# Rope attention: first loads issued during the projections, single PSUM banks, a new order plan

### Which function is being tuned?

```python
mod = (silu(c) @ wmod).reshape(6, 256)           # sa, ca, ga, sb, cb, gb
h = layernorm(x) * (1 + ca) + sa
q, k, v = (h @ w.T for w in (wq, wk, wv))        # 16 heads of 16
q, k = rope(q), rope(k)
scores = q @ k.T / 4                             # 2048 x 2048 per head
scores = where(later, -inf, scores)              # causal
attn = softmax(scores) @ v
x = x + ga * (attn @ wo.T)
# then a routed feed-forward, a decay attention (16 heads of 128), a ternary feed-forward
```

### What was edited?

A class `Stacks` now owns q, k, the values with their column of ones (`vg`) and the mask, from before the projections on. After each of the first three turns' stores, the same queue issues 24 loads of that turn's 512 columns for head groups 0 and 1; the last turn's 24 loads stand at the head of the attention. The fills of `vg` and the casts of the mask move to the first block of the projections. The PSUM is cut anew: the maxima get three single banks in rotation (one reduction per head, 640 where there were 320), the scores for the exponential four banks (three before). The values product could be cut in two, but with `HALF` equal to `GN` it stays whole, as before. Group 1's steps now run upward in `cq`. The loads of groups 2 and 3 are issued in eight parts, at successive values products. The order comes from a new greedy model.

```diff
+    def load(self, eng, parts_dram, side, g, at, done):
+        dst, parts = ((self.q, Q_PART), (self.k, K_PART))[side]
+        for j, which in enumerate(parts):
+            src = parts_dram[side, which, g * (HG * DK):(g + 1) * (HG * DK), at]\
+                .rearrange("(pair hh r) s -> hh r pair s", hh=2, r=DK)
+            for hh in range(2):
+                to = hh * 64 + j * DK
+                eng.dma_start(dst[to:to + DK, g % 2, :, at].bitcast(F32), src[hh]).then_inc(done, 16)
+
+    def load_chunk(self, eng, parts_dram, g, j):
+        for side in (1, 0):
+            self.load(eng, parts_dram, side, g, slice(j * GN, (j + 1) * GN), self.sem[f"g{g}c{j}"])
...
             def _(gp):
+                chain = Chain(gp, sem["pool"])
                 for hh in range(2):
-                    nc.gpsimd.memset(stacks[1][hh * 64 + 32:hh * 64 + 64].bitcast(F32), 1.0)
+                    chain.link(nc.gpsimd.memset(stacks.k[hh * 64 + 32:hh * 64 + 64].bitcast(F32), 1.0))
+                chain.link(nc.gpsimd.memset(stacks.vg[:], 0.0))
+                chain.link(nc.gpsimd.memset(stacks.vg[:, :, :, :, DK:DK + 1], 1.0))
+                gp.wait_ge(sem["mask"], 32)
+                chain.link(nc.gpsimd.tensor_copy(stacks.mask[:], mask_f[:]))
+                nc.gpsimd.tensor_copy(stacks.idm[:], idm_f[:])
...
             sp.wait_ge(sem["store"], 64)
+            if g < GROUPS - 1:
+                for head_group in range(2):
+                    stacks.load_chunk(sp, parts_dram, head_group, g)
...
-        with nc.Fori(1, GROUPS - 1) as g:
+        for g in range(1, GROUPS - 1):
...
+MB, SB = 3, 4
+HALF = GN
+BANKS = {"max": 2, "shift": 1, "turn": 1}
+STEPS = [(g, cq) for g in range(HGROUPS) for cq in (range(GROUPS) if g < HGROUPS - 1 else (3, 2, 1, 0))]
...
-STEPS = [(0, 0), (0, 1), (0, 2), (0, 3), (1, 3), (1, 2), (1, 1), (1, 0),
-         (2, 0), (2, 1), (2, 2), (2, 3), (3, 3), (3, 2), (3, 1), (3, 0)]
...
+    def urgency(self, kind, at):
+        if kind == "values":
+            return (0.0, 1.0, 0.5, 0.0, -1.0)[self.e // 2 - self.b]
+        return {"max": self.dve - at - 1.2, "exp": self.act - at - 0.8, "shift": -2.0, "turn": 1.0}[kind]
...
+            for _ in range(2):
+                self.dve = max(self.dve, self.pe + self.SEEN) + self.reduce(piece[3])
+                self.bank_taken(self.dve)
...
+            if kb and w > HALF and not self.half:
+                self.half = 1
+                self.order.append(("values", s, kb, 0))
+                self.pe = at + self.values(HALF)
+                return
...
+    plan = Plan(steps)
+    while plan.turned < len(steps):
+        plan.take_sums()
+        starts = plan.starts()
+        soon = min(starts.values()) + 0.15
+        at, kind = min(((at, kind) for kind, at in starts.items() if at <= soon),
+                       key=lambda x: plan.urgency(x[1], x[0]))
+        plan.take(kind, at)
+    return plan.order
...
+            due, at = [], {}
+            for n, entry in enumerate(order):
+                if entry[0] == "values" and entry[3]:
+                    s, kb = entry[1:3]
+                    gi, cq = steps[s]
+                    if s == last_step[gi] and kb == GT * (cq + 1) - 1 and gi + 2 < HGROUPS:
+                        due += [(gi + 2, side, q, s) for q in range(GROUPS) for side in (1, 0)]
+                    elif due:
+                        at[n] = due.pop(0)
+            return at
...
-                for j in range(GROUPS):
-                    load_side(sp, 1, 0, slice(j * GN, (j + 1) * GN), sem[first_loads[j]])
-                    if j == 0:
-                        sp.dma_start(mask_f[:], ins["mask"]).then_inc(sem["mask"], 16)
-                        sp.dma_start(idm_f[:], ins["halves"]).then_inc(sem["mask"], 16)
-                load_group(sp, 1)
-                for entry in order:
+                for head_group in range(2):
+                    stacks.load_chunk(sp, parts_dram, head_group, GROUPS - 1)
+                at_entry = next_loads()
+                for n, entry in enumerate(order):
...
-                    v.wait_ge(sem["pm"], n + 1)
-                    nc.vector.tensor_reduce(pm[:, s % 2, t, 2 * pr:2 * pr + 2, p], PM[at % 2][:, :, 0:w], AX.X,
-                                            ALU.max).then_inc(sem["red"], 1)
...
+                    for hh in range(2):
+                        v.wait_ge(sem["pm"], 2 * n + hh + 1)
+                        nc.vector.tensor_reduce(pm[:, s % 2, t, 2 * pr + hh, p:p + 1], PM[(at + hh) % MB][:, 0:w], AX.X,
+                                                ALU.max).then_inc(sem["red"], 1)
...
+                    out = [take_bank(pe, at + hh) for hh in range(2)]
                     for hh in range(2):
                         on = slice(hh * 64, hh * 64 + TERMS)
-                        last = nc.tensor.matmul(out[:, hh, 0:w], qst[on, gi % 2, pr, cq * GN + t * P:cq * GN + (t + 1) * P],
+                        last = nc.tensor.matmul(out[hh][:, 0:w], qst[on, gi % 2, pr, cq * GN + t * P:cq * GN + (t + 1) * P],
                                                 kst[on, gi % 2, pr, p * GN:p * GN + w], start=True, stop=(p < cq))
+                        if p < cq:
+                            last.then_inc(sem["pm"], 1)
...
-                        if e + hh >= 3:
-                            pe.wait_ge(sem["exp"], e + hh - 2)
+                        if e + hh >= SB:
+                            pe.wait_ge(sem["exp"], e + hh - SB + 1)
                         on = slice(hh * 64, hh * 64 + TERMS + 2)
-                        nc.tensor.matmul(ST[(e + hh) % 3][:, off:GN], kst[on, gi % 2, pr, kb * P:(kb + 1) * P],
+                        nc.tensor.matmul(ST[(e + hh) % SB][:, off:GN], kst[on, gi % 2, pr, kb * P:(kb + 1) * P],
...
+                    first = off + HALF if kb and GN - off > HALF else off
+                    on = slice(off, first) if half == 0 else slice(first, GN)
```

More of the change, by code:

```diff
@@ L256, in modulation, with __init__ @@
         sem.clear()
+class Stacks:
+    def __init__(self, nc, ctx):
+        sb = lambda n, s, dt: ctx.enter_context(nc.sbuf_tensor(n, s, dt))
+        self.q = sb("qst", [P, 2, HG // 2, S], F32R)
+        self.k = sb("kst", [P, 2, HG // 2, S], F32R)
+        self.vg = sb("vg", [P, 2, TILES, HG, VW], F32)
+        self.idm = sb("idm", [P, 2, P], BF16)
+        self.mask = sb("mask", [P, 2, P], BF16)
+        self.sem = Stage(nc, ctx, "rs", "mask", *[f"g{g}c{j}" for g in range(2) for j in range(GROUPS)])
+    def load(self, eng, parts_dram, side, g, at, done):
[9 more added lines that the diff above has]
+            self.load(eng, parts_dram, side, g, slice(j * GN, (j + 1) * GN), self.sem[f"g{g}c{j}"])
+CHUNK_LOADS = 16 * 2 * 2 * len(Q_PART)
 def rope_front(nc, bank, x, v_all, stacks, ident, eps, mods, parts_dram, ins):
@@ L273, in rope_front @@
         part = sb("part", [P, 4, 2, GN], F32R)
-        sem = Stage(nc, c, "rf", *LN_SEMS, "load", "qk", "v", "turned", "vcopy", "high", "parts", "store")
+        idm_f = sb("idm_f", [P, 2, P])
+        mask_f = sb("mask_f", [P, 2, P])
+        sem = Stage(nc, c, "rf", *LN_SEMS, "load", "mask", "qk", "v", "turned", "vcopy", "high", "parts", "store",
+                    "pool")
         heads = 2 * D // DK
@@ L438, in pieces @@
             for t in range(GT) for p in range(cq + 1) for pr in range(HG // 2)]
-def attention_order(steps):
[L450 to L564, removed]
@@ new lines, with __init__, width, bank_taken @@
+class Plan:
+    pair = staticmethod(lambda w: 0.012 + 0.437e-3 * w)
+    reduce = staticmethod(lambda w: 0.085 + 1.016e-3 * w)
+    exp = staticmethod(lambda w: 0.065 + 0.84e-3 * w)
+    values = staticmethod(lambda w: 0.09 + 1.66e-3 * w)
+    SWITCH, MASKS, SEEN, FREE, TURN, ROWS, CUT, LOAD = 0.1, 0.14, 0.2, 0.1, 0.5, 3.2, 1.0, 30.0
+    def __init__(self, steps):
+        self.steps = steps
+        self.blocks = [(s, kb) for s, (_, cq) in enumerate(steps) for kb in range(GT * (cq + 1))]
+        self.maxima = [(s, piece) for s, (_, cq) in enumerate(steps) for piece in pieces(cq)]
+        self.last_step = {g: s for s, (g, _) in enumerate(steps)}
+        self.order = []
+        self.pe = self.dve = self.act = 0.0
+        self.paired = False
+        self.m = self.e = self.b = self.half = self.shifted = self.summed = self.turned = 0
+        self.banks, self.exps, self.av, self.exped = [0.0] * MB, [0.0] * SB, [0.0] * NB, []
+        self.part, self.row, self.sum, self.group_done = {}, {}, {}, {}
+    def width(self, b):
+        s, kb = self.blocks[b]
+        return GN - max(0, kb - GT * self.steps[s][1]) * P
+    def bank_taken(self, until):
+        self.banks = self.banks[1:] + [until + self.FREE]
+    def starts(self):
+        out = {}
+        if self.m < len(self.maxima):
+            g = self.steps[self.maxima[self.m][0]][0]
+            if g < 2 or g - 2 in self.group_done:
+                out["max"] = max(self.banks[1], self.group_done[g - 2] + self.LOAD if g >= 2 else 0.0)
```

(176 more changed lines are left out.)

22 lines of the change are left out of this document (9 added, 13 removed).

### What does the profiler show before the change?

One profiled execution on the slowest core, in us unless ns is written; L12 is line 12 of the kernel. 1 busy time (PEld: TensorE's weight loads), 2 busy tenths in 40 slices (PEclk: granted clock), 3 DMA queues, 4 the chain that ended last, 5 costly groups with the idle time before them and its releaser, 6 DMA issues. The chain is left out here.

```text
span 1705.3 us, 24703 instructions
## 1 busy us (share of the span) xinstructions
PE 1483.9 (87%) x9408; PEld 1063.4 (62%) x9408; DVE 924.6 (54%) x1549; ACT 759.4 (45%) x1415; POOL 415.1 (24%) x377
## 2 busy tenths in 40 slices
PE   3844999999999997984899999999999999996697
PEld 1532443444344323552898889898989889886577
DVE  5743678868888301567253544535353535356554
ACT  1211455766676653323344444444343534442454
POOL 3010000101100001001243433334251525243233
PEclk7975678989999855996899999999999999998799
DMA  3257000600600000002000000000000000001100
GB/s 149 99 147 106 1 1 1 76 2 2 75 1 2 2 0 27 1 1 81 32 1 31 0 31 0 31 0 31 0 0 31 0 31 0 31 0 56 68 26 25
DMA packets 16498, 51.06 MB, mean 30 GB/s; under 512 B 3379, under 2 KB 4148, under 8 KB 13236
## 3 DMA queue, kind: packets, MB, share of 16 engines
q1 hardware_dynamic: 15284, 48.67, 11.0%
q10 hardware_dynamic: 1152, 1.57, 0.5%
HBM read 37.39 MB, written 12.58 MB: 29 GB/s over the span
## 5 line engine op out<-in xcount | busy, mean ns | idle before, releaser
L713 DVE TENSOR_REDUCE ra_pm<-psum 128x2 f32<-128x1024 f32 (+3 forms) x320 | 326.3, 1061 | 112.8 <-PE psum L792 69.3
L762 ACT ACTIVATE ra_prob<-psum 128x512 f32<-128x512 f32 (+3 forms) x640 | 297.8, 536 | 186.7 <-PE psum L813 184.9
L813 PE MATMUL psum<-qst,kst 50*128 50x512 f32 (+3 forms) x640 | 202.3, 500 | 34.6 <-DMA qst<-ra_srow 21.9
L813 PEld LDWEIGHTS psum<-qst,kst 50*128 50x128 f32 x640 | 95.9, 211 | 194.7 <-ACT ra_prob L762 132.6
L94 PE MATMUL psum<-h1h,da_wh 128*128 128x512 f32 x384 | 162.2, 422 | 25.3 <-PEq L70 25.3
L829 PE MATMUL psum<-ra_prob,ra_vg 128*32 128x512 f32 (+3 forms) x1280 | 177.6, 632 | 3.2 <-POOL ra_prob L691 2.4
L786 PE MATMUL psum<-kst,qst 48*128 48x512 f32 (+3 forms) x640 | 150.2, 461 | 29.3 <-DMA qst<-qk_parts 20.0
L95 PE MATMUL psum<-h1l,da_wh 128*128 128x512 f32 x384 | 153.4, 400 | 0.0
L96 PE MATMUL psum<-h1h,da_wl 128*128 128x512 f32 x384 | 153.2, 399 | 0.0
L1535 DVE TENSOR_SCALAR da_ktok<-psum,da_kbdec 128x512 f32<-128x512 f32 x64 | 48.1, 751 | 185.7 <-PE psum L1405 185.7
L786 PEld LDWEIGHTS psum<-kst,qst 48*128 48x128 f32 x640 | 72.2, 212 | 73.6 <-DVE ra_pm L713 38.0
(11 more groups left out here) (224 smaller groups left out, 3019.3 us busy)
## 6 DMA issues: line engine op xcount, KB each, us to landing
first_raw<-in_wpair SPq DMA_DIRECT2D x9, 1024.0 KB, 4.8
qk_parts<-rf_part SPq DMA_DIRECT2D x16, 512.0 KB, 4.0
qst<-qk_parts SPq DMA_DIRECT2D x18, 256.0 KB, 11.2
kst<-qk_parts SPq DMA_DIRECT2D x18, 256.0 KB, 22.0
mod_wm<-in_wmod SPq DMA_DIRECT2D x2, 1536.0 KB, 8.0
x<-in_x SPq DMA_DIRECT2D x1, 2048.0 KB, 13.9
x_saved<-x SPq DMA_DIRECT2D x4, 512.0 KB, 6.9
da_wo_raw<-in_wo SPq DMA_DIRECT2D x8, 256.0 KB, 4.9
```

Source lines behind the costliest of these rows:

```text
L713: nc.vector.tensor_reduce(pm[:, s % 2, t, 2 * pr:2 * pr + 2, p], PM[at % 2][:, :, 0:w], AX.X, ALU.max).then_inc(sem["red"], 1)
L762: nc.scalar.activation(prob[:, b % NB, h, off:GN], ST[e % 3][:, off:GN], ACT.Exp, scale=float(DK) ** -0.5).then_inc(sem["exp"], 1)
L813: nc.tensor.matmul(ST[(e + hh) % 3][:, off:GN], kst[on, gi % 2, pr, kb * P:(kb + 1) * P], qst[on, gi % 2, pr, cq * GN + off:(cq + 1) * GN] ...
```

### How fast was the old version?

| | us |
|---|---|
| median of 3 runs (lowest, highest) | 1693.0 (1679.47, 1694.61) |
| the profiled execution's own time | 1707.09 |
| its span | 1705.3 |
| TensorE / VectorE / ScalarE / GpSimd busy in the span | 1483.9 / 924.6 / 759.4 / 415.1 |
| mean granted TensorE clock, share of full | 0.896 |
| first and last matmul for maxima (L786) start at | 125.1 and 570.2 |
| first and last exponential (L762) start at | 162.1 and 658.5 |

### Faster or slower?

Slower: a run takes 2.3% more time than it did.

The changed kernel took 1729.51 us, median of 4 runs (1727.0 to 1734.85), against 1693.8 us for the kernel before (4 runs, 1679.47 to 1700.24). The ratio is 1.0231, 95% interval 1.0190 to 1.0272: slower by 2.3%, or 35.7 us between the medians. The profiled span grew from 1705.3 to 1729.7 us, the last exponential's start moved from 658.5 to 689.2. The profiled execution of the kernel before took 1707.09 us, longer than all four that are compared here, so that differences between the two traces understate the loss.

A forecast was written before the change was run, and what follows sets the result against it. It took VectorE's maxima, then the leftover exponentials, to set the pace. Terms: -30 + 8 - 58 + 37 = -43 us, about -65 with a higher clock, giving 1628 us, range 1575 to 1680.

The forecast's parts named there:

- The start, 30 us saved, 8 given back in the projections: Attention's start: early loads remove most of two TensorE waits, about 30 us; longer GpSimd fills and 24 more issues per turn return 8.
- The tail, 58 us less: After the last maxima: new order and fourth scores bank feed ScalarE earlier, leaving a tail of 30 us instead of 88.
- More reductions, 25 us: On VectorE: 320 more instructions, some 155 ns fixed each, at most 50 us, reduced by half for overlap to 25.
- Less work ahead of VectorE, 12 us: Three banks leave VectorE less during a whole values product; better priorities return part of its idle time; 12 us lost together.
- the way to the other side: Rival: VectorE stalls 0.35 us in each of 320 pairs beside 50 us fixed cost, about 1765 us; slower: 0.10.
- A higher clock early and late, from 43 us to 65: TensorE's granted clock should stay higher early and late, taking the summed gain from 43 to about 65 us.

### Why was the prediction wrong?

The forecast was 1628 us, a gain of 65; the change cost 35.7.

The main cause: a pair of maxima (the scores of two heads, a bank each) waits for two of only three banks, and the second is freed by the first reduction of the pair before. TensorE and VectorE then take turns instead of working side by side. In one pair of the trace TensorE needed 1.07 us from its first weights to the next reduction, while VectorE had one reduction of 0.65 us left and then idled 0.59. Over the attention VectorE's idle time ahead of the reductions rose from 112.8 to 166.4 us, TensorE's waits for reductions from 8.0 to 91.5. With sequence and banks kept and the wait parted, so that each matmul waits for its own bank (and each head's masks follow its own matmul), TensorE waited 7.6 us for reductions and the kernel took 1693.81 us, 0.9956 (0.9927 to 0.9986) of the kernel before run beside it, where the change took 1.0231 of the kernel before run beside that: the whole loss is gone. With four banks for maxima and three for scores, planned anew, it took 1672.0 us (0.9903); that same sequence on three banks for maxima took 1.0477.

Taking it away removes the loss, not the whole miss: the kernel then stands where it was before, and the forecast gain of 65 us is still not there. Other steps were off too.

The steps of the forecast, one by one:

- **The start, 30 us saved, 8 given back in the projections: the saving nearly right, the price too small.** Of TensorE's two waits in the kernel before, 20.0 us for the first loads and 21.2 for the first rows of maxima, 15.1 us were left together, as it still stands 14.5 us until the last turn's stores have landed: 26 us saved. But each of three turns of the projections now ends with 24 loads issued at 0.46 us, behind stores that must land first; a turn takes 20.6 to 22.1 us in place of 13.3 to 15.7, and the last turn's stores come 21.0 us later (107.15 to 128.15). The first exponential came 5 us earlier (157.1 against 162.1), not 22. With the early loads alone the time was 1.0001 of the kernel before (0.9963 to 1.0039): nothing.
- **The tail, 58 us less: right as a length, wrong as a gain.** From the last maxima to the last exponential it fell from 88.3 to 22.3 us. But what is not left for the tail is done earlier, between the maxima, on the same TensorE, and the stretch from first to last matmul for maxima grew by 85.8 us (445.1 to 530.9). The tail does not go with the time: the fastest kernel, with four banks for maxima, has one of 75.8 us, the one with the wait parted 22.4.
- **More reductions, 25 us: measured 34.7 of busy time** (326.3 to 361.0), of which 19 remain (345.7) where VectorE is seldom starved, with four banks: instructions that follow each other closely overlap in part (there, ten of 512 elements in a row took 6.29 us). The Trainium skill, VectorE: DVE Perf Modes, in its section on the TRN2 errata, gives 120 cycles at 0.96 GHz beside one per element for reading PSUM; an estimate from it is 658 ns for 512 elements and 40 us for 320 more instructions. The trace had 685 ns and 35 us. This was not the main cause: with 640 reductions and four banks the kernel was faster than before. What they cost in the changed kernel is not shown apart.
- **Less work ahead of VectorE, 12 us: the step that failed.** The forecast saw three banks leave less ahead of VectorE while a whole values product holds TensorE, and trusted the new priorities to hide most of that; it did not see that a pair waits for a reduction of the pair before. The idle time grew by 53.6 us, 0.17 us for each of 320 pairs. The stall stood in the forecast as the way to the other side, at 0.35 us a pair, a figure from no row, and 1765 us, at one chance in ten: too dear in its price, right in its direction.
- **A higher clock early and late, from 43 us to 65: late, yes; in the main stretch it fell.** The 22 us were worked out from no row. The tail ran at 1.00, before at 0.62. From the first exponential to the last maxima the granted clock was 0.81, before 0.88; the levels are 1.2 and 2.4 GHz (0.50 from 136 to 157 us, 1.00 in the tail), and 0.81 is a mixture. The stretches of the other runs do not give a rule: 0.67 with 2958 matmuls in 634 us (four banks for maxima and three for scores, under a sequence planned for three and four), 0.81 with 2958 in 510 us (the change), 0.83 with 2956 in 478 us (the wait parted), 0.84 with 2766 in 504 us (the change's banks under the sequence planned for four and three), 0.88 with 2752 in 408 us (before), 0.93 with 2764 in 395 us (four and three, planned for them). The Trainium skill, TensorE: Matmul & The Clock Gate, in its section on what is actually happening, says that activity releases the throttle; five of these six stretches stand in that order, but the one at 0.84 let fewer matmuls through in a us than those at 0.81 and 0.83. A low clock lets fewer through by itself, and no run held it fixed, so how much of the 36 us is the clock's is not known.

What stays open: how the rest, from 0.9956 with the wait parted to 0.9903 with four banks, divides between the fourth bank and the sequence planned for it. The two sequences can't be compared on one set of banks, since each is worse on the other's: 1.0477 of the kernel before against 1.0231 with three banks for maxima, 1.0842 against 0.9903 with four. Open is also how the gain of the parted wait divides between the wait and the order of the masks.

### What carries over to other kernels?

Count buffers in units of what a producer takes at once: three single banks for a producer that needs two are one and a half slots, and here the handover shows in the trace as two engines that each name the other as releaser. If one bank must go, let each instruction wait for its own bank, where that costs nothing. When an in-order sequence is planned for a set of buffers, plan it again for another set, and read a run that keeps the old one with care.

### What had not been expected of the hardware

Small DMAs are paid for on the queue that issues them: 24 of 64 KB took 11.1 us of issuing (73.71 to 84.77 us), 0.46 us each, where one landed 2.3 us after its issue (median), and the three turns of the projections that issue them became 5 to 7 us longer each. And the same work has two prices on TensorE: the eight matmuls of one whole values product took 1.94 us in the changed kernel's trace at 415.40 us, at a granted clock of 0.50, and 1.07 us at 419.63 us, at 1.00. What one engine must do while the other waits for it so costs more at the lower level; that the waits themselves brought the clock down is not shown.
